# An audio tower layer on one core: queries turned in the projection, key sums moved into the exponentials, gating by four, and another order of the work

## The chip, the core and the metric

The kernel runs on one NeuronCore of a Trainium2 chip. The core has five engines with a queue of instructions each: TensorE (PE, matmuls and transposes), VectorE (DVE), ScalarE (ACT, activations and copies), GpSimd (POOL) and SyncE (SP, which issues DMAs). Each queue is worked off in order; an instruction waits for semaphores that other queues raise. The metric is the device time of one execution in microseconds (us), as the median of the runs.

## What is computed

32 sequences of 121 positions (S) with 128 channels (C), all in float32. A context-5 projection with relu and batch normalisation gives h; attention and a mixture of experts are added to it, each on a layer norm of h:

```python
q = jax.nn.relu(q)
k = jax.nn.relu(k)
k_sum = k.sum(axis=-1, keepdims=True)
attn = jnp.einsum('bhnd,bhmd->bhnm', q, k) / (k_sum + EPS)      # 8 heads of 16
attn = jax.nn.softmax(attn, axis=-1)
out = jnp.einsum('bhnm,bhmd->bhnd', attn, v)
...
gate_probs = jax.nn.softmax(x @ gate_w.T, axis=-1)
top_v, top_i = jax.lax.top_k(gate_probs, TOP_K)                 # 4 of 16 experts
routed = routed + combine[:, e:e + 1] * _mlp(x, re_w1[e], re_b1[e], re_w2[e], re_b2[e])   # 128 -> 512 -> 128, gelu
shared = shared + _mlp(x, se_w1[j], se_b1[j], se_w2[j], se_b2[j])   # two of them, on every token
```

The sum of the keys at position n divides row n of the scores, so that each row of the scores has one divisor per head.

## The kernel before

The kernel is written by hand, engine by engine, with semaphores; the order of the work on each engine is the order of the code. It has six stages.

1. Loads, the context projection, batch normalisation and the first layer norm.
2. The attention loop. `slots(slot, -4, -13)` calls each engine's `slot(i)`; in it every block `if lives(i - k)` does one step for sequence `b = i - k`, so that one pass of the loop works at some ten sequences at different steps. On PE, for one sequence: transpose the normalised rows (line 662), project the keys twice, once for the even and once for the odd heads with the other heads' weights zero (L612, `wk` is two matrices), project queries and values together (L639, 256 columns), sum the keys by head (L681, two matmuls), transpose the scaled queries (L634), scores (L655: four matmuls of 32 contraction rows and 242 columns, both parities at once), transpose the probabilities of two halves of four heads (L620, L674), multiply with the values (L690, L593), transpose and project the output (L645, L667, L601), and after the second layer norm transpose the row (L606) and multiply with the gate (L626). DVE adds the query bias (L1172), takes the reciprocal of the key sums and scales the queries' relu with it (L1125); its maxima (L1084) go to ACT as the bias of the exponentials (L846).
3. Gating on DVE (`gating`, L1021 to L1077): the four largest logits of each token, their experts, a running count by expert, and each token's row in a table sorted by expert (`slot_u`). It goes by groups of eight sequences (GS = 8); three groups are meant to go beside the attention loop, from DVE's slot 19 on, the fourth behind it. PE counts across positions (`ranks`, three small matmuls, and `totals`). POOL then writes every token's row four times to DRAM (`ordered`) by indirect DMA (`scatter`, L472), 128 of them.
4. The shared experts, in eight chunks of four sequences: `up` (L583, eight matmuls of 484 columns) with gelu on ACT (L836), `down` (L714, 32 matmuls), and DVE adds the result (`add_shared`, L1183). Of chunk 0 six `up` come while the attention loop runs out.
5. The tables of the tiles: from `totals` DVE works out the tails (`tail_u`) and which expert and which row each of 136 tiles of 128 rows has (L1194 to L1211), and then the gate weights, in three steps between DVE and ACT (`gates`, L913 to L916). ACT's queue has `gates` behind the gelus of chunk 2 and ahead of those of chunk 3.
6. The routed experts, tile by tile (L741, L750, L761), with the rows read back from `ordered`, and the sum.

A PE bank for scores is free again when both halves' exponentials of the sequence before are done: `after(pe, s_exp[0], b)`, `after(pe, s_exp[1], b)` ahead of L655. `up` waits until the gelu four matmuls earlier has read its bank.

## Time and profile before

| | |
|---|---|
| median of 3 runs | 691.98 us (690.2 to 695.64) |
| the profiled execution: its own time | 694.53 us |
| its span, first to last instruction | 692.7 us |
| PE busy | 636.6 us, 92% |
| ACT busy | 385.9 us, 56% |
| POOL busy | 339.0 us, 49% |
| DVE busy | 334.3 us, 48% |
| mean granted clock of TensorE | 0.94 of full |

The shares are means over stages of quite different make, so that each stage is to be read by itself: the views used are the timeline of one engine (each row a start, a busy time, a line and the tensors, with the idle time before it and what ended it in brackets) and the table of stretches. A matmul of float32 that isn't a transpose stands as two records, so that four matmuls are x8. A row of the table of stretches has the stretch, its length, the busy us of PE, PEld (the weight loads), DVE, ACT and POOL with the number of instructions, the granted clock of TensorE as a share of full, the share of the DMA engines and GB/s. The ends of matmuls are modelled and overlap the next start; what a group costs is read from one start to the next.

### The profile page before, as it was taken

The page shows a single profiled execution, that of the slowest core. Times are in us where ns is not written, and L with a number is a line of the kernel's source. Part 1 is how long each engine was busy: PE and PEld are TensorE (multiplying, and loading weights), DVE is VectorE, ACT ScalarE, POOL GpSimd, SP SyncE. Part 2 cuts the span into 40 slices and gives each one's busy share as a digit, 9 for nine tenths or more (in the row PEclk, how much of TensorE's full clock was granted, in tenths as well). Part 3 has the DMA queues.
Part 4 walks back from the last instruction along what each step waited for, and adds up shares of the span by engine and source line. Part 5 has one row for each costly group of instructions (what it writes and reads, how often), then busy time and mean ns, then how long its engine had stood idle before and what let it go on. Part 6 is the DMA issues. An engine that isn't in the chain of part 4 may idle for free.

```text
span 692.7 us, 17679 instructions
## 1 busy us (share of the span) xinstructions
PE 636.6 (92%) x4770; PEld 511.4 (74%) x4771; DVE 334.3 (48%) x1159; ACT 385.9 (56%) x1240; POOL 339.0 (49%) x404
## 2 busy tenths in 40 slices
PE   4779999999998699999989999999999999999497
PEld 1457777777775376776789999999999999899232
DVE  1536777798874546320034444444444444444143
ACT  2738988888873414534435555555555555555254
POOL 1069600003778778777714444444444444444354
PEclk9659999999985779999999999999999999999699
DMA  8990000000111132111122222222222222210697
GB/s 183 331 256 3 3 1 3 3 1 19 47 48 48 45 74 72 44 46 48 47 66 75 67 59 66 61 61 64 63 63 61 64 63 61 64 52 31 147 248 195
DMA packets 53721, 51.15 MB, mean 74 GB/s; under 512 B 11136, under 2 KB 43233, under 8 KB 53617
## 3 DMA queue, kind: packets, MB, share of 16 engines
q1 hardware_dynamic: 42874, 33.26, 19.3%
q0 software_dynamic: 10496, 16.95, 8.2%
q8 instruction: 34, 0.56, 0.4%
q14 instruction: 38, 0.31, 0.2%
q10 hardware_dynamic: 279, 0.07, 0.1%
HBM read 31.34 MB, written 21.00 MB: 76 GB/s over the span
## 4 chain that ended last, share of the span: by engine, by line
PE 85%; DMA 5%; DVE 3%; issue 2%; SPq 2%; ACT 2%; POOL 0%; DVEq 0%; ACTq 0%
PE ps L761 21%; PE ps L750 18%; PE ps L714 8%; PE ps L583 8%; PE ps L655 3%; DMA w_all<-results 3%; PE ps L639 2%; PE ps L612 2%; PE ps L674 2%; PE ps L741 2%; PE ps L601 2%; PE ps L620 2%; PE ps L593 2%; SPq L425 2%; PE ps L645 2%
## 5 line engine op out<-in xcount | busy, mean ns | idle before, releaser
L931 ACT ACTIVATE hg_t<-ps,w_flat 128x128 f32<-128x128 f32 x544 | 155.0, 368 | 142.3 <-PE ps L750 141.2
L495 POOL DMA_INDIRECT results<-pad_v,xg x136 | 135.0, 993 | 164.6 <-DVE pad_v L1266 161.9
L761 PE MATMUL ps<-w_all,hg_t 128*128 x1088 | 154.2, 285 | 8.7 <-issue 6.5
L472 POOL DMA_INDIRECT ordered<-store,slot_u x128 | 135.3, 1057 | 36.9 <-issue 35.7
L761 PEld LDWEIGHTS ps<-w_all,hg_t 128*128 128x128 f32 x1088 | 131.8, 191 | 24.8 <-issue 22.1
L750 PE MATMUL ps<-w_flat 128*128 128x128 f32 x1088 | 144.3, 276 | 0.8 <-DVE w_flat L1259 0.8
L750 PEld LDWEIGHTS ps<-w_flat 128*128 128x128 f32 x1088 | 132.2, 192 | 1.4 <-DVE w_flat L1259 1.0
L1248 DVE COPY w_flat<-w_all 128x516 f32 x136 | 59.9, 440 | 71.9 <-issue 71.9
L1266 DVE COPY pad_v<-ps 128x128 f32<-128x128 f32 x136 | 39.6, 291 | 93.2 <-PE ps L761 92.9
L836 ACT ACTIVATE act_t<-ps,cols_sb 128x484 f32<-128x484 f32 x64 | 41.8, 664 | 61.8 <-PE ps L583 55.7
L846 ACT ACTIVATE w_flat<-ps,top_s 121x121 f32<-121x121 f32 x256 | 71.2, 374 | 0.1
L714 PEld LDWEIGHTS ps<-w_sb,act_t 128*121 128x121 f32 x512 | 59.6, 189 | 4.5 <-issue 4.0
L714 PE MATMUL ps<-w_sb,act_t 128*121 128x128 f32 x512 | 60.1, 279 | 0.0
L583 PE MATMUL ps<-xt_all,w_sb 128*128 128x484 f32 x128 | 58.3, 606 | 0.0
L467 POOL COPY store<-ids_u 121x4 uint32<-121x4 uint32 x32 | 6.8, 212 | 83.7 <-DVE slot_u L1077 83.4
L453 POOL TENSOR_SCALAR store<-y_all,mean,rstd 121x128 f32<-121x128 f32 x32 | 25.6, 801 | 36.5 <-ACT bq_all L831 36.5
L583 PEld LDWEIGHTS ps<-xt_all,w_sb 128*128 128x128 f32 x128 | 24.8, 202 | 24.0 <-issue 23.1
L1084 DVE TENSOR_REDUCE top_s<-ps 121x4 f32<-121x484 f32 x64 | 39.2, 654 | 2.0 <-PE ps L655 1.9
L854 ACT COPY w_flat<-ps 121x484 f32<-121x484 f32 x64 | 36.9, 577 | 5.7 <-PE ps L674 3.9
L1183 DVE SCALAR_TENSOR_TENSOR y_all<-ps,y_all 121x512 f32<-121x512 f32 x8 | 5.5, 692 | 71.2 <-PE ps L714 71.2
L1259 DVE COPY w_flat<-ps 128x128 f32<-128x128 f32 x136 | 38.2, 281 | 2.1 <-issue 1.7
L741 PE MATMUL ps<-wide_sb,xg 128*128 128x128 f32 x136 | 37.1, 274 | 0.0
(179 smaller groups left out, 828.3 us busy)
## 6 DMA issues: line engine op xcount, KB each, us to landing
xg<-ordered SPq DMA_DIRECT2D x136, 64.5 KB
w_all<-results SPq DMA_DIRECT2D x8, 896.0 KB
w_all<-re_w SPq DMA_DIRECT2D x4, 1024.0 KB, 8.2
w_all<-re_w SPq DMA_DIRECT2D x16, 256.0 KB, 7.1
results<-pad_v,xg POOLq DMA_INDIRECT x136
ordered<-store,slot_u POOLq DMA_INDIRECT x128, 2.5
y<-y_all SPq DMA_DIRECT2D x8, 224.0 KB
w_flat<-xT SPq DMA_DIRECT2D x6, 187.5 KB
```

The source lines that it names most:

```text
L472: pool.indirect_dma_start(ordered, bass.IndirectOffsetOnAxis(ap=slot_u[:, k, b:b + 1], axis=0), x2_rows[:, b, :], None).then_inc(sorted_in ...
L495: pool.indirect_dma_start(results, bass.IndirectOffsetOnAxis(ap=xg_ids[:, t % U, C:C + 1], axis=0), yg[:, t % R, :], None).then_inc(yg_out ...
L583: nc.tensor.matmul(ps[:, fb % banks, 0:CW], w1_sb[:, e, fb * P:(fb + 1) * P], xt_all[:, bass.ts(c, CB), :], start=True, stop=True).then_in ...
L714: mm = nc.tensor.matmul(ps[0:S, bank, s * C:(s + 1) * C], act_t[:, e, fb, s * S:(s + 1) * S], w2_sb[:, e, fb, :], start=(e == 0 and fb == ...
L741: nc.tensor.transpose(ps[:, 6 + q % 2, 0:TS], xg[:, q, 0:C], ident).then_inc(xg_psum, 1)
L750: mm = nc.tensor.matmul(ps[:, 2 + q % 2, fb * TS:(fb + 1) * TS], w_t[:, q % 4, fb * P:(fb + 1) * P], xg_t[:, q % 4, :], start=True, stop=True)
L761: mm = nc.tensor.matmul(ps[:, 4 + r % 2, 0:C], hg_t[:, r % 4, fb, :], w_all[:, e, at:at + C], start=(fb == 0), stop=(fb == FB - 1))
L836: nc.scalar.activation(act_t[:, e, fb, :], ps[:, fb % banks, 0:CW], ACT.Gelu, bias=column("b1", e * FB + fb)).then_inc(f1_sb, 1)
L846: e = nc.scalar.activation(prob[:, b % 2, half, n, :], ps[0:S, h // G, h % G * S:(h % G + 1) * S], ACT.Exp, bias=top_s[:, b % 4, h:h + 1])
L931: g = nc.scalar.activation(hg_t[:, q % 4, fb, :], ps[:, 2 + q % 2, fb * TS:(fb + 1) * TS], ACT.Gelu, bias=w_t[:, q % 4, F + fb:F + fb + 1])
L1248: v.tensor_copy(w_t[:, r % 4, :], w_all[:, e, 0:WU]).then_inc(w_t_sb, 1)
L1266: v.tensor_copy(yg[:, r % R, :], ps[:, 4 + r % 2, 0:C]).then_inc(yg_sb, 1)
```

## The change

- Queries: the key projection has one matrix, and the queries are projected turned (channel by position), so that the transpose of the queries and their copy go. ACT makes two copies of the relu'd queries, one with the odd heads' channels zeroed and one with the even heads' (a column `parity` as the scale). The scores become eight matmuls of 121 columns; the sum of the keys is one matmul.
- Key sums: the scores are no longer divided on the query's side. DVE multiplies the four maxima of each half with the reciprocal of the key sums (`scale_max`, twice a sequence), and ACT takes the reciprocal as the scale of the exponential. The bias addition and the scaling of the queries on DVE go.
- Gating: groups of four (GS = 4), eight of them, the first begun at DVE's slot 14; groups 0 to 4 have their counts in the loop, 5 to 7 behind it. `ranks` has two matmuls.
- Scatters: the id column of a group of four is written while the group before or behind is being scattered; scatters of two neighbouring groups take turns.
- Shared chunk 0: its eight `up` and its `down` in four parts stand in the last slots of the attention loop, and two `up` of chunk 1. `totals` stands behind the `up` of chunk 2.
- The order of the blocks in `slot` is another on PE, ACT and DVE.

```diff
-    GS = 8
-    HALF = 4
+    GS = 4
     CAP = N + TS
     NULL_AT = E * CAP
     SPARE = 16
     WU = F + FB
-    FIRST_G = 8
-    IN_LOOP = 3
-    AHEAD = 6
+    GATE_AT = 14
+    NG = B // GS
+    RANK_B = GATE_AT + GS - 6
+    IN_LOOP = (B - 1 - RANK_B) // GS + 1
...
+        def up_bank(c, n):
+
+            return (6, 0, 1, 2, 3, 6, 0, 1)[n] if c == 0 else (n + 2) % 4
...
+            units = [(q, k) for n in range(-1, NG) for q, k in ((n + 1, 0), (n, 2), (n + 1, 1), (n, 3)) if 0 <= q < NG]
+            early = [k > 0 and n > 0 and units[n - 1][0] != q for n, (q, k) in enumerate(units)] + [False]
+            for n, (q, k) in enumerate(units):
+                if not early[n]:
+                    write_ids(q, k)
                 pool.wait_ge(ids_set, n + 1)
-                for u in range(HALF):
-                    scatter(n, u)
-                    if u == HALF - 2 and (n + 1) % (2 * K) != 0:
-                        write_ids(n + 1)
+                for u in range(GS):
+                    if u == GS - 1 and early[n + 1]:
+                        write_ids(*units[n + 1])
+                    scatter(q, k, u)
...
+            def up(c, n):
+
+                e, fb = n // FB, n % FB
+                if c > 0:
+                    pe.wait_ge(f1_sb, c * SH * FB + n - 3)
...
+                    nc.tensor.matmul(ps[0:S, MD, KS_AT:KS_AT + H], k_t[:, b % 4, :], head_of, start=True, stop=True).then_inc(ks_psum, 1)
...
+                    nc.tensor.matmul(ps[:, MA, 0:S], wk, xlnt[:, b % 2, :], start=True, stop=True)
+                    nc.tensor.matmul(ps[:, MA, S:2 * S], wq, xlnt[:, b % 2, :], start=True, stop=True).then_inc(k_psum, 1)
...
+                    nc.tensor.matmul(ps[0:S, MD, V_AT:V_AT + C], xlnt[:, b % 2, :], wv, start=True, stop=True).then_inc(v_psum, 1)
...
+                    for g in range(G):
+                        for j in range(P // HP):
+                            rows_j = slice(HP * j, HP * j + HP)
+                            mm = nc.tensor.matmul(ps[0:S, j, g * S:(g + 1) * S], q_t[rows_j, b % 4, g, :], k_t[rows_j, b % 4, :],
+                                                  start=True, stop=True)
+                    mm.then_inc(s_psum, 1)
...
+                    down(0, 1)
+                if i == B + 9:
+                    down(0, 2)
+                    pe.wait_ge(ranked, IN_LOOP + 1)
+                if i == B + 10:
+                    down(0, 3)
+                if i == B + 11:
+                    up(1, 0)
+                    up(1, 1)
...
+            def totals():
+                pe.wait_ge(ranked, NG)
+                pe.wait_ge(before_ok, NG + 1)
+                nc.tensor.matmul(ps[0:S, MD, 0:E], every, before_now[:, NG, :], start=True,
+                                 stop=True).then_inc(totals_psum, 1)
+
+            for c in range(1, PRE):
+                for n in range(2 if c == 1 else 0, SH * FB):
+                    up(c, n)
+                    if c == 1 and n == FB - 1:
+                        pe.wait_ge(lg_sb, NCH)
+                        ranks(NG - 2)
+                if c == 2:
+                    totals()
                 for s in range(CB):
-                    for e in range(SH):
-                        if s == 0:
-                            if e == 0:
-                                after(pe, shared_sb, c - 1, 10 ** 6)
-                            pe.wait_ge(f1_sb, c * (SH * FB) + (e + 1) * FB)
-                        for fb in range(FB):
-                            mm = nc.tensor.matmul(ps[0:S, bank, s * C:(s + 1) * C], act_t[:, e, fb, s * S:(s + 1) * S],
-                                                  w2_sb[:, e, fb, :], start=(e == 0 and fb == 0),
-                                                  stop=(e == SH - 1 and fb == FB - 1))
-                mm.then_inc(f2_psum, 1)
-
-            def totals():
-                pe.wait_ge(before_ok, B // GS + 1)
-                nc.tensor.matmul(ps[0:S, 7, 0:E], every, before_now[:, B // GS, :], start=True,
-                                 stop=True).then_inc(totals_psum, 1)
-
-            for c in range(PRE):
-                for n in range(AHEAD if c == 0 else 0, SH * FB):
-                    if c == 0 and n == SH * FB - 1:
-                        for g in range(IN_LOOP, B // GS):
-                            ranks(g, 6)
-                        totals()
-                    up(c, n // FB, n % FB)
-                down(c)
+                    down(c, s)
+                if c == 1:
+                    pe.wait_ge(ranked, NG - 1)
+                    ranks(NG - 1)
...
-                                                 bias=top_s[:, b % 4, h:h + 1])
+                                                 bias=top_s[:, b % 4, h:h + 1], scale=krec[:, b % 4, h:h + 1])
...
+                    nc.scalar.activation(k_t[:, b % 4, :], ps[:, MA, 0:S], ACT.Relu, bias=column("bk"))
+                    for g in range(G):
+                        cp = nc.scalar.activation(q_t[:, b % 4, g, :], ps[:, MA, S:2 * S], ACT.Relu, bias=column("bq", g),
+                                                  scale=column("parity", g))
+                    cp.then_inc(k_sb, 1)
...
+                if i in (B + 6, B + 7):
+                    for n in range(3) if i == B + 6 else range(3, SH * FB):
+                        gelu(0, n)
...
+                def scale_max(b, half):
+                    of = slice(4 * half, 4 * half + 4)
+                    dve.wait_ge(s_max[half], b + 1)
+                    dve.wait_ge(ks_rec, b + 1)
+                    v.tensor_tensor(top_s[:, b % 4, of], top_s[:, b % 4, of], krec[:, b % 4, of],
+                                    ALU.mult).then_inc(s_top[half], 1)
...
+            def gating(i):
+                g, step = (i - GATE_AT) // GS, (i - GATE_AT) % GS
                 if step == 0:
+                    if 0 <= g - 1:
+                        if g - 1 >= IN_LOOP:
+                            add_before(g - 1)
+                        spread(g - 1)
+                    if 0 <= g < NG:
+                        maxima(g)
                 elif step == 1:
+                    if 0 <= g - 1:
+                        find_slots(g - 1)
+                    if 0 <= g < NG:
+                        places(g, 0, 3)
+                elif 0 <= g < NG:
+                    if step == 2:
+                        places(g, 3, 4)
+                        picks(g)
+                    else:
+                        count_up(g)
...
-            then(v.tensor_tensor(tail_at[:, :], total[:, :], region_at, ALU.add))
-            then(v.tensor_scalar(tail_at[:, :], tail_at[:, :], 1.0, None, ALU.add))
+            then(v.tensor_scalar(tail_at[:, :], total[:, :], 1.0, None, ALU.add))
             v.tensor_copy(tail_u[:, :], tail_at[0:1, :]).then_inc(totals_ok, 1)
             add_shared(0)
+            then(v.tensor_tensor(total[:, :], total[:, :], region_at, ALU.subtract))
```

How this stands in the queues, at three places. PE in one slot of the attention loop (`wide_sb` holds the fixed matrices, `hg_t` the turned keys, `xlnt` the turned rows; in the last brackets of a row: partitions x columns, and how many). Before:

```order
L634 MATMUL ps<-wide_sb,q_row 128x121
L639 MATMUL ps<-wide_sb,xlnt 121x256
L645 MATMUL ps<-wide_sb,o_pad 121x128 x2
L655 MATMUL ps<-hg_t,q_t 121x242 x4
L662 MATMUL ps<-wide_sb,store 128x121
L667 MATMUL ps<-wide_sb,onorm 128x121
L674 MATMUL ps<-wide_sb,w_flat 121x121 x4
L681 MATMUL ps<-wide_sb,hg_t 121x8 x2
```

Now:

```order
L656 MATMUL ps<-wide_sb,store 128x121
L661 MATMUL ps<-wide_sb,hg_t 121x8
L666 MATMUL ps<-xlnt,wide_sb 128x121
L667 MATMUL ps<-xlnt,wide_sb 128x121
L673 MATMUL ps<-wide_sb,w_flat 121x121 x4
L682 MATMUL ps<-wide_sb,xlnt 121x128
L688 MATMUL ps<-wide_sb,o_pad 121x128 x2
L700 MATMUL ps<-hg_t,q_t 121x121 x8
L707 MATMUL ps<-wide_sb,onorm 128x121
L718 MATMUL ps<-wide_sb,w_flat 121x121 x4
L727 MATMUL ps<-wide_sb,xt_all 121x16
```

The query transpose (L634 before) has gone, values are 128 columns instead of 256 for values and queries, the key sum is one matmul, and the scores are eight matmuls of 121 columns instead of four of 242.

ACT where the attention loop runs out, with the semaphores that each waits for (L836 before and L861 now are chunk 0's gelus; L891/L893 and L893/L895 are the logarithm and exponential of the last second layer norm). Before:

```order
L904 COPY o_t<-ps 128x121 [waits pr_psum,o_t_psum]
L866 COPY xt_all<-ps 128x121 [waits x2t_psum]
L891 ACTIVATE rstd<-var_all,eps_col 121x4 [waits var2]
L893 ACTIVATE rstd<-rstd 121x4 [waits ln2_log]
L836 ACT_TABLE_LOAD
L836 ACTIVATE act_t<-ps,cols_sb 128x484 [waits f1_psum]
```

Now:

```order
L861 ACT_TABLE_LOAD
L861 ACTIVATE act_t<-ps,cols_sb 128x484 [waits f1_psum] x3
L910 COPY o_t<-ps 128x121 [waits pr_psum,o_t_psum]
L926 COPY xt_all<-ps 128x121 [waits x2t_psum]
L861 ACTIVATE act_t<-ps,cols_sb 128x484 [waits f1_psum] x5
L893 ACT_TABLE_LOAD
L893 ACTIVATE rstd<-var_all,eps_col 121x4 [waits var2]
L895 ACT_TABLE_LOAD
L895 ACTIVATE rstd<-rstd 121x4 [waits ln2_log]
L926 COPY xt_all<-ps 128x121 [waits x2t_psum] x4
L861 ACT_TABLE_LOAD [waits f1_psum]
```

The gelus of chunk 0 stand ahead of the last layer norm's logarithm now, and each of logarithm, exponential and the next gelu has a table load of its own.

PE behind the attention loop (L583 and L591 are `up`, L714 and L604 `down`, L721 and L741 `totals`, the small ones between are `ranks`). Before, chunk 0's last `up` to the end of chunk 1:

```order
L546 MATMUL ps<-rank,wide_sb 121x16
L547 MATMUL ps<-before_now,wide_sb 121x16
L548 MATMUL ps<-wide_sb 121x16
L583 MATMUL ps<-xt_all,w_sb 128x484
L546 MATMUL ps<-rank,wide_sb 121x16
L547 MATMUL ps<-before_now,wide_sb 121x16
L548 MATMUL ps<-wide_sb 121x16
L721 MATMUL ps<-before_now,wide_sb 121x16
L583 MATMUL ps<-xt_all,w_sb 128x484
L714 MATMUL ps<-w_sb,act_t 121x128 x32
L583 MATMUL ps<-xt_all,w_sb 128x484 x8
L714 MATMUL ps<-w_sb,act_t 121x128 x32
```

Now, from chunk 1 to chunk 3's `up`:

```order
L546 MATMUL ps<-before_now,wide_sb 121x16
L591 MATMUL ps<-xt_all,w_sb 128x484 x4
L604 MATMUL ps<-w_sb,act_t 121x128 x32
L545 MATMUL ps<-rank,wide_sb 121x16
L546 MATMUL ps<-before_now,wide_sb 121x16
L591 MATMUL ps<-xt_all,w_sb 128x484 x8
L741 MATMUL ps<-before_now,wide_sb 121x16
L604 MATMUL ps<-w_sb,act_t 121x128 x32
L591 MATMUL ps<-xt_all,w_sb 128x484 x8
```

`totals`, which stood ahead of chunk 0's `down`, now stands between the `up` and the `down` of chunk 2.

## Rows read from the trace of the kernel before

**Rows 1.** the stretch 80 to 100 us: busy PE, PEld, DVE, ACT, POOL; clock; DMA
```profile
80.00:100.00 20.00, 19.58 (x205) 14.67 (x205) 14.79 (x58) 17.53 (x66) 1.75 (x4) 1.00 0.01 2
```

**Rows 2.** timeline of PE, one attention slot: start, us, line, out<-in, records
```profile
121.60 0.30 PE L634 MATMUL ps<-wide_sb,q_row 121*128 121x121 f32 x1
121.74 0.60 PE L639 MATMUL ps<-wide_sb,xlnt 128*121 128x256 f32 x2
122.37 0.45 PE L645 MATMUL ps<-wide_sb,o_pad 128*121 128x128 f32 x2
122.75 0.69 PE L655 MATMUL ps<-hg_t,q_t 32*121 32x242 f32 x8
123.36 0.32 PE L662 MATMUL ps<-wide_sb,store 121*128 121x121 f32 x1
...
124.05 0.49 PE L681 MATMUL ps<-wide_sb,hg_t 128*121 128x8 f32 x4
...
124.47 0.41 PE L690 MATMUL ps<-w_flat,pad_v 121*32 121x121 f32 x8
```

**Rows 3.** timeline of PE: the score matmuls of sequences 0, 21, 30 and 31
```profile
46.98 1.18 PE L655 MATMUL ps<-hg_t,q_t 32*121 32x242 f32 x8
...
153.24 0.69 PE L655 MATMUL ps<-hg_t,q_t 32*121 32x242 f32 x8
...
202.53 0.69 PE L655 MATMUL ps<-hg_t,q_t 32*121 32x242 f32 x8
...
209.50 1.18 PE L655 MATMUL ps<-hg_t,q_t 32*121 32x242 f32 x8
```

**Rows 4.** timeline of PE: tail of the gating, shared chunks, first tile
```profile
243.83 0.59 PE L546 MATMUL ps<-rank,wide_sb 121*121 121x16 f32 x2 [5.70 <-DVE rank L1058]
...
247.45 9.01 PE L714 MATMUL ps<-w_sb,act_t 128*121 128x128 f32 x64
...
256.30 6.66 PE L583 MATMUL ps<-xt_all,w_sb 128*128 128x484 f32 x16
...
351.68 0.38 PE L741 MATMUL ps<-wide_sb,xg 128*128 128x128 f32 x2
```

**Rows 5.** two stretches of the drain, columns as in rows 1
```profile
204.00:208.00 4.00, 4.00 (x33) 3.53 (x31) 2.72 (x8) 2.59 (x10) 3.08 (x4) 0.50 0.19 50
...
240.00:244.00 4.00, 0.17 (x1) 0.17 (x2) 3.83 (x24) 0.00 (x0) 3.20 (x5) 0.63 0.18 47
```

**Rows 6.** timeline of DVE: gating of the last eight sequences, then totals
```profile
239.48 0.70 DVE L1027 MAX8 top<-hg_t 121x8 f32<-121x16 f32 x8
...
245.38 0.29 DVE L1018 TENSOR_TENSOR within<-rank,ps 121x128 f32<-121x128 f32 x1 [1.38 <-PE ps L548]
...
247.64 0.17 DVE L1188 COPY total<-ps 121x16 f32<-121x16 f32 x1
```

**Rows 7.** timeline of DVE: tile tables and the first gate step
```profile
257.11 0.36 DVE L1194 TENSOR_SCALAR tiles_of<-total 121x16 f32<-121x16 f32 x1
...
270.20 0.69 DVE L1183 SCALAR_TENSOR_TENSOR y_all<-ps,y_all 121x512 f32<-121x512 f32 x1 [3.61 <-PE ps L714]
...
275.09 0.40 DVE L1215 TENSOR_TENSOR gate_v<-top 121x128 f32<-121x128 f32 x1
```

**Rows 8.** timeline of ACT: table loads, gelu and the gates' exponentials
```profile
226.67 1.28 ACT L836 ACT_TABLE_LOAD   x1
227.96 0.66 ACT L836 ACTIVATE act_t<-ps,cols_sb 128x484 f32<-128x484 f32 x1
...
278.60 0.63 ACT L913 ACTIVATE w_flat<-w_flat 121x512 f32<-121x512 f32 x1
...
281.66 0.31 ACT L916 ACTIVATE gate_v<-gate_v 121x128 f32<-121x128 f32 x1 [2.23 <-DVE gate_v L1224]
```

**Rows 9.** timeline of POOL: the first id copy and the last scatter
```profile
165.29 0.19 POOL L467 COPY store<-ids_u 121x4 uint32<-121x4 uint32 x1 [83.38 <-DVE slot_u L1077]
...
343.65 1.01 POOL L472 DMA_INDIRECT ordered<-store,slot_u  x1 [0.30 <-issue]
```

More of the change, by code:

```diff
@@ new lines, in down @@
+            def down(c, s):
+                bank = 4 + c % 2 if c else 6
+                if s == 0 and c == 0:
+                    pe.wait_ge(f1_sb, 6)
+                if s == 0 and c > 2:
+                    pe.wait_ge(shared_sb, c - 1)
+                for e in range(SH):
+                    if s == 0:
+                        pe.wait_ge(f1_sb, c * (SH * FB) + (e + 1) * FB)
+                    for fb in range(FB):
+                        mm = nc.tensor.matmul(ps[0:S, bank, s * C:(s + 1) * C], act_t[:, e, fb, s * S:(s + 1) * S],
+                                              w2_sb[:, e, fb, :], start=(e == 0 and fb == 0),
+                                              stop=(e == SH - 1 and fb == FB - 1))
+                if s == CB - 1:
+                    mm.then_inc(f2_psum, 1)
@@ new lines, in slot @@
+                if lives(i - 7):
+                    b = i - 7
+                    pe.wait_ge(p_t_sb[1], b + 1)
+                    pt0_free(i, "o", o=i - 7, a=i - 6, w=i - 7)
+                    for n in range(4):
+                        mm = nc.tensor.matmul(ps[HP * n:HP * n + HP, PT0, 1 * S:2 * S],
+                                              v_pad[:, b % 4, 4 + n, :], prob_t[:, b % 2, 1, n, :],
+                                              start=True, stop=True)
+                    mm.then_inc(pv_psum, 1)
@@ new lines, in slot @@
+                if i == B + 7:
+                    down(0, 0)
+                if i == B + 8:
+                    ranks(IN_LOOP)
+            slots(slot, -4, -12)
+            def totals():
[11 more added lines that the diff above has]
+                    totals()
+                for s in range(CB):
+                    down(c, s)
+                if c == 1:
+                    pe.wait_ge(ranked, NG - 1)
+                    ranks(NG - 1)
@@ L919, in _ @@
                 after(act, f2_psum, c, 10 ** 6)
-                for n in range(AHEAD - 1 if c == 0 else 0, SH * FB):
-                    gelu(c, n // FB, n % FB)
+                for n in range(SH * FB if c else 0):
+                    gelu(c, n)
                 if c == 2:
@@ new lines, in add_before, with maxima, places @@
+                v.tensor_tensor(within[:, :, :], rank[:, :, :].rearrange("s e b -> s b e"),
+                                ps[0:S, MD, RK_AT:RK_AT + E].unsqueeze(1).broadcast_to([S, GS, E]),
+                                ALU.add).then_inc(ranked, 1)
+            def maxima(g):
+                dve.wait_ge(lg_sb, g + 1)
+                for b in range(GS * g, GS * g + GS):
+                    v.max(out=top[:, b, :], in_=logits[:, b, :]).then_inc(top_sb, 1)
+            def places(g, lo, hi):
+                for b in range(GS * g + lo, GS * g + hi):
+                    dve.wait_ge(top_sb, b + 1)
+                    v.max_index(out=place[:, b, :], in_max=top[:, b, :], in_values=logits[:, b, :]).then_inc(place_sb, 1)
```

570 lines of the change are left out of this document (252 added, 318 removed).

## The prediction

> **What bounds the kernel now.** I read the stretches first, then PE's timeline through the attention loop, its end and the start of the tiles, and then the two engines on which PE waits there. In the attention loop PE is busy 19.58 of 20 us, ACT 17.53, DVE 14.79 [rows 1]: PE sets the pace, with ACT close behind. From the scores of sequence 0 to those of 21 a slot takes (153.24 - 46.98) / 21 = 5.06 us; from 21 to 30, where a first group is gated, (202.53 - 153.24) / 9 = 5.48 [rows 3]. The last scores start at 209.50, and chunk 1 of the shared experts starts at 256.30 [rows 3, 4]: 46.8 us in which the pipeline empties, at half the clock (granted 0.50, the 1.2 GHz level, [rows 5]), DVE gates eight sequences alone with PE idle for 5.70 us, and the clock falls again in that idle [rows 4, 5]. Seven chunks then take (351.68 - 256.30) / 7 = 13.63 us each, without a gap, and the tiles begin [rows 4]. They couldn't begin sooner: POOL's scatters run from 165.29 to 344.66 without a rest [rows 9], and the first tile's transpose comes 7.0 us behind the last. Two chains, PE's and POOL's, thus end together. From the tiles on nothing changes; the prediction is the start of the first tile.
>
> **Attention loop.** PE loses the query transpose (121.60 to 121.74: 0.14), one of two key-sum matmuls (half of 124.05 to 124.47: 0.21) and half of the values-and-queries matmul (half of 121.74 to 122.37: 0.31) [rows 2]. The scores stream as many columns as before, in eight matmuls instead of four. The old four take 0.61 (122.75 to 123.36); four matmuls of 121 columns beside each other take 0.41 (values, L690), so that eight are 0.61 if only columns count and 0.82 if each four pay anew: 0 to 0.21 more, and I take 0.2, by the L690 row, the nearest in size [rows 2]. The Trainium skill, "TensorE: Matmul & The Clock Gate", The mechanism, says that weight loads overlap running matmuls only where the row group differs; the second four use the first four's row groups, so by it the second round pays anew, and the sum stays. PE's slot becomes 5.06 - 0.66 + 0.2 = 4.6 us.
>
> ACT keeps its count: two relu'd queries and one keys' relu take the place of two keys' relus and a queries' copy, all of one size; the scale of an exponential is an operand as its bias is, and I count it at nothing (no row here shows it on an exponential). ACT's 17.53 / 20 x 5.06 = 4.4 us a slot [rows 1] is just under PE's 4.6. DVE loses two 121x128 operations and gains two of 121x4, which I count at nothing (a gain of 0.2 is possible): 14.79 / 20 x 5.06 = 3.7 [rows 1]. To that comes the gating. Eight sequences cost DVE 239.48 to 243.83 and 245.38 to 247.64, 6.6 us [rows 4, 6]. Four are half of it, 3.3, plus what doesn't shrink: eight group operations, of which a small one still takes 0.17 [rows 6]; 3.3 to 4.2, I take 3.6, over four slots 0.9. DVE then needs 4.6 too. Where three engines need 4.4 to 4.6 in a fixed order, the slot is longer than the largest. Before, the gating slots took 0.4 over the plain ones [rows 3], with one busy engine and two looser; I take the same, 5.0, between 4.6 and 5.5.
>
> DVE's gating starts with its slot 14, at sequence 10. The first scores come one slot earlier on PE, but behind three ACT operations: 0 to 5 us sooner, I take 2, to 45. Ten plain slots are 46, with 0.7 more for the cold start; 21 gating slots are 105. The last scores start at 197 instead of 209.5.
>
> **The drain.** PE's own work from there to chunk 1: eight `up`, 6.5; one `down`, 13.63 - 6.5 = 7.1 [rows 4]; some 1.7 slots of attention left, 8. That is 21.6, and the trace's 46.8 is the other end. Added waits: `up` 5 stands behind a table load of 1.28 and a gelu of 0.66 [rows 8], of which about 1.3 shows; `down` of chunk 0 needs all eight gelus, about 2 late; then the last layer norm: its logarithm and its exponential each stand behind a load of 1.28 now (the queue of ACT shows both, where before there was none), and the last four sequences' rows, their transposes and logits are queued on it: 2.6 and the chain's own 1.5. The next gelu's load falls beside `down`. Sum 29. The clock was at half through this stretch; now full matmuls fill it, but it also holds four waits, and I add 2 for a part at half (0 to 8). 31 instead of 46.8.
>
> The table loads are also where a page speaks against the change. In the trace the load lasts 1.28 and the gelu starts 0.01 later [rows 8]. The Trainium skill, "ScalarE: Activation LUTs", What ACT_TABLE_LOAD costs, adds a drain to the load, 2.66 in all; by that the two loads would be an estimated 5.3 and the drain 2.8 longer, and the trace does not show it.
>
> **The gates' chain, the step that gives time back.** `totals` moves from ahead of chunk 0's `down` to behind chunk 2's `up`; `gates` stays in ACT's queue ahead of chunk 3's gelus. From `totals` DVE has: three short operations, 0.6; `add_shared`, 0.7; one operation more than before, 0.2; then 257.11 to 275.49 less the wait of 3.61, 14.8 [rows 6, 7]. So ACT can start the gates' exponentials 16.3 us after `totals`; ACT, DVE, ACT take 278.60 to 281.97, 3.4; the load 1.28; the first gelu 0.66 [rows 8]: 21.7. PE meanwhile has chunk 2's `down`, 7.1, and four `up` of chunk 3, 3.25; the fifth waits for the first gelu's bank. It idles 21.7 - 10.4 = 11.3 us. Before, two chunks lay between, and PE never waited. After the 5.70 us of idle PE ran at half pace: a `down` of 9.01 instead of 7.1, and 3.6 us for what takes half [rows 4]; that is 3.7 more, and I put the same 3.6 behind this idle.
>
> **The others.** Scatters: the first slots are ready behind sequence 15's scores, at about 120, the second group four slots later, against 11 us of work: a wait of 9. Then 179 us as now (with skewing, less): 308, and 7 to the first rows: 315. The tails that SP writes hang on `totals`, which comes at about 249, as before. Both end ahead of the shared experts. Three pairs of `ranks` and `totals` add 1 to the shared chunks. The smaller constants and the missing bias row are under 1.
>
> **Sum.** 197 + 31 = 228 for chunk 1; 7 x 13.63 = 95.4; 11.3 + 3.6 + 1. The first tile starts at 339 instead of 351.7: 12.7 us less. The profiled execution took 694.53, so 682; the median lies 2.5 below it, so **679**.
>
> **Rivals.** (a) The three engines keep step at 4.6 in the gating slots and the drain runs at full clock: 21 x 0.4 + 2 = 10 less, 669. For it: the loop's blocks stand in another order on all engines, and the wait of PE on the logits may go. Against: no slack is left anywhere. (b) No idle at chunk 3, because DVE's chain runs faster or PE reaches `totals` sooner than I think: 15 less, 664. Against: each of its operations waits for the one before. (c) Lockstep: gating slots of 5.5 as now, and a drain at half clock, 37: 10.5 + 6 more, 695, within 1% of now. For it: the trace's own 5.48. (d) Slower: DVE's gating makes the bound. `scale_max` of the second half stands behind the addition that waits for the projection, and the next scores wait for its exponentials; a group's operations ahead of them push every later score. From 5.9 us a gating slot on it decides: at 6.1, 21 x 1.1 = 23 more, 702. Against: DVE needs 4.6 only. (e) The change doesn't do what it says: the scatters, still one every 1.3 us or so, bind the tiles. Only if they start no sooner than now is the time unchanged, and their start hangs on no more than group 0's slots.
>
> **How the numbers follow.** My forecast has 0.5 (672 to 686), (a) 0.17, (b) 0.05, (c) 0.18, (d) 0.08, (e) 0.02. The range leaves out (b), (d) and the end of (c): 667 to 692. About 1%, 7 us, is what a measurement of this kernel tells from no change. Faster by more than that: (a), (b) and nearly all of the forecast, 0.70; the same: (c), (e) and the forecast's edge, 0.22; slower 0.08.
>
> **What would show it.** Scores 4.6 apart early and 5.0 in the gating; the last at 197; no POOL wait at the tiles; three more table loads on ACT; PE idle for some 11 us in chunk 3 behind a gelu, and its clock down after it; the first tile at 339. I am wrong if the gating slots are not near 5.0, if the drain isn't near 31, or if that idle isn't there.

## The result, and the profile after

The changed kernel takes 698.9 us (median of 8 runs, 695.91 to 700.15) against 693.61 for the kernel before on the same chip: ratio 1.0067, 95% interval 1.0042 to 1.0093, slightly slower and not 12 to 15 us faster. Its profiled execution has a span of 697.0 us and took 699.13. Forecast and trace at the places that the sum went through:

| | forecast | trace after |
|---|---|---|
| first scores | 45 | 46.30 |
| slot, plain / gating | 4.6 / 5.0 | 5.20, every fourth 5.71 (mean 5.32) |
| last scores | 197 | 210.96 |
| last scores to chunk 1 | 31 | 34.1 (`down` at 251.53, less 6.5 for `up`) |
| idle of PE in chunk 3 | 11.3 | 10.91 |
| half clock behind it | 3.6 | 3.1 |
| last scatter ends | 308 | 323.2 |
| first tile | 339 | 355.09 |

14 of the 16 us by which the first tile was missed are there at the last scores. The fourth slot is not one of DVE's gating: it has the logarithm and the exponential of the layer norm on ACT, 0.53 us (205.37 to 205.90), and so have slots ahead of the gating (77.71). The timeline of PE in the changed kernel, first and last scores, chunk 1's `down`, `up` behind the gates and the first tile:

```profile
46.30 1.19 PE L700 MATMUL ps<-hg_t,q_t 32*121 32x121 f32 x16
...
210.96 0.70 PE L700 MATMUL ps<-hg_t,q_t 32*121 32x121 f32 x16 [0.31 <-ACT w_flat L871]
...
251.53 7.29 PE L604 MATMUL ps<-w_sb,act_t 128*121 128x128 f32 x64
...
287.11 6.51 PE L591 MATMUL ps<-xt_all,w_sb 128*128 128x484 f32 x8 [10.91 <-ACT act_t L861]
...
355.09 0.38 PE L767 MATMUL ps<-wide_sb,xg 128*128 128x128 f32 x2
```

The stretches of the attention loop (columns as in [rows 1]):

```profile
80.00:100.00 20.00, 18.23 (x220) 14.59 (x217) 13.56 (x56) 19.84 (x64) 1.61 (x3) 1.00 0.01 2
180.00:200.00 20.00, 18.39 (x213) 14.53 (x211) 16.71 (x77) 19.86 (x64) 16.09 (x19) 1.00 0.18 48
```

Against [rows 1] PE fell from 19.58 to 18.2 and ACT rose from 17.53 to 19.84: ACT is full, in plain slots as in gating ones, and DVE, on which rival (d) hung, isn't. The costliest groups of ACT between 100 and 200 us say why. Of the changed kernel (line, out<-in, shapes, count | busy us, mean ns of one):

```profile
L871 ACT ACTIVATE w_flat<-ps,top_s,krec 121x121 f32<-121x121 f32 x152 | 57.5, 488 | 0.0
...
L903 ACT ACTIVATE q_t<-ps,cols_sb 128x121 f32<-128x121 f32 x38 | 16.1, 509 | 0.0
L901 ACT ACTIVATE hg_t<-ps,cols_sb 128x121 f32<-128x121 f32 x18 | 7.5, 419 | 0.0
```

Of the kernel before, where the exponentials had the bias alone:

```profile
L846 ACT ACTIVATE w_flat<-ps,top_s 121x121 f32<-121x121 f32 x157 | 44.2, 372 | 0.0
```

The exponential went from 372 to 488 ns; the query relus, which have a bias and a scale too, take 509, the key relu with a bias alone 419. The ends of one record overlap the next start, so the price is read from starts. The timeline of ACT over one slot of the changed kernel:

```profile
193.19 1.53 ACT L871 ACTIVATE w_flat<-ps,top_s,krec 121x121 f32<-121x121 f32 x4
194.54 0.63 ACT L879 COPY w_flat<-ps 121x484 f32<-121x484 f32 x1
194.99 0.45 ACT L901 ACTIVATE hg_t<-ps,cols_sb 128x121 f32<-128x121 f32 x1
195.24 0.88 ACT L903 ACTIVATE q_t<-ps,cols_sb 128x121 f32<-128x121 f32 x2
195.92 0.36 ACT L910 COPY o_t<-ps 128x121 f32<-128x121 f32 x1
196.28 0.56 ACT L879 COPY w_flat<-ps 121x484 f32<-121x484 f32 x1
196.74 0.27 ACT L919 COPY xlnt<-ps 128x121 f32<-128x121 f32 x1
196.89 1.50 ACT L871 ACTIVATE w_flat<-ps,top_s,krec 121x121 f32<-121x121 f32 x4
198.24 0.29 ACT L926 COPY xt_all<-ps 128x121 f32<-128x121 f32 x1
198.38 1.53 ACT L871 ACTIVATE w_flat<-ps,top_s,krec 121x121 f32<-121x121 f32 x4
```

From 193.19 to 198.38 ACT never waits, 5.19 us. Two query relus take 195.92 - 195.24 = 0.68, and four exponentials 194.54 - 193.19 = 1.35. One slot of ACT in the kernel before:

```profile
92.96 0.26 ACT L899 COPY xlnt<-ps 128x121 f32<-128x121 f32 x1 [0.54 <-PE ps L662]
...
93.94 1.12 ACT L846 ACTIVATE w_flat<-ps,top_s 121x121 f32<-121x121 f32 x4
95.06 0.26 ACT L866 COPY xt_all<-ps 128x121 f32<-128x121 f32 x1
95.22 1.12 ACT L846 ACTIVATE w_flat<-ps,top_s 121x121 f32<-121x121 f32 x4
96.21 0.28 ACT L874 COPY q_t<-ps 128x121 f32<-128x121 f32 x1
96.36 0.64 ACT L881 ACTIVATE hg_t<-ps,cols_sb 128x121 f32<-128x121 f32 x2
96.86 0.60 ACT L854 COPY w_flat<-ps 121x484 f32<-121x484 f32 x1
```

The old exponentials take 1.12 from the first group's start to the copy behind it and 0.99 from the second group's to the next copy, together 2.11 a slot; now 2.70, or 0.59 more, 0.07 for each of eight. PE in the changed kernel, around the same slot:

```profile
189.67 0.70 PE L700 MATMUL ps<-hg_t,q_t 32*121 32x121 f32 x16
190.30 0.32 PE L707 MATMUL ps<-wide_sb,onorm 121*128 121x121 f32 x1
...
194.87 0.70 PE L700 MATMUL ps<-hg_t,q_t 32*121 32x121 f32 x16 [0.50 <-ACT w_flat L871]
```

PE waits 0.50 for the exponentials of the sequence before, since the scores have one set of banks. The drain and the gates, on ACT (the loads of the last layer norm, then the gates' exponentials) and in the stretch where PE idles:

```profile
232.78 1.28 ACT L893 ACT_TABLE_LOAD   x1
234.07 0.30 ACT L893 ACTIVATE rstd<-var_all,eps_col 121x4 f32<-121x4 f32 x1
234.39 1.28 ACT L895 ACT_TABLE_LOAD   x1
235.68 0.20 ACT L895 ACTIVATE rstd<-rstd 121x4 f32<-121x4 f32 x1
...
281.87 0.63 ACT L935 ACTIVATE w_flat<-w_flat 121x512 f32<-121x512 f32 x1 [14.12 <-DVE gate_v L1246]
```

```profile
280.00:284.00 4.00, 0.00 (x0) 0.00 (x0) 2.90 (x9) 0.83 (x2) 3.20 (x5) 0.50 0.39 99
```

ACT's queue stands 14.12 us at the gates with chunk 3's gelus behind them, PE has no bank to write, and the clock falls to its lower level (granted 0.50, 1.2 GHz). Four `up`, which take 3.25 us at full clock, then take 6.34 (287.11 to 293.45, where `down` starts), 3.1 more.

### The profile page after: what moved, and what is told of

Its sections match the earlier page's. It is cut to its first block, busy times and chain, and to the rows that moved or that the text cites. A ratio compares the mean times of both kernels' runs of the same rounds, so it can differ in the third digit from the quotient of the medians.

```text
span 697.0 us, 17965 instructions
## 1 busy us (share of the span) xinstructions
PE 619.7 (89%) x4936; PEld 505.5 (73%) x4937; DVE 331.5 (48%) x1195; ACT 414.1 (59%) x1242; POOL 337.7 (48%) x404
## 3 DMA queue, kind: packets, MB, share of 16 engines
q1 hardware_dynamic: 42874, 33.20, 19.3%
## 4 chain that ended last, share of the span: by engine, by line
PE 64%; ACT 19%; issue 6%; DMA 4%; DVE 4%; SPq 2%; POOL 0%; ACTq 0%; DVEq 0%
PE ps L787 21%; PE ps L776 17%; ACT w_flat L871 9%; PE ps L591 8%; PE ps L604 7%; DMA w_all<-results 3%; PE ps L767 2%; ACT q_t L903 2%; SPq L425 2%; ACT w_flat L879 2%; PE ps L515 1%; DMA w_flat<-xT 1%; ACT o_t L910 1%; ACT xt_all L926 1%; ACT hg_t L901 1%
## 5 line engine op out<-in xcount | busy, mean ns | idle before, releaser
L871 ACT ACTIVATE w_flat<-ps,top_s,krec 121x121 f32<-121x121 f32 x256 | 95.8, 485 | 0.3 <-DVE top_s L1127 0.3
L591 PE MATMUL ps<-xt_all,w_sb 128*128 128x484 f32 x128 | 59.8, 613 | 12.3 <-ACT act_t L861 12.3
L861 ACT ACTIVATE act_t<-ps,cols_sb 128x484 f32<-128x484 f32 x64 | 41.1, 665 | 45.4 <-PE ps L591 40.1
L604 PEld LDWEIGHTS ps<-w_sb,act_t 128*121 128x121 f32 x512 | 59.3, 189 | 4.7 <-issue 2.9
L604 PE MATMUL ps<-w_sb,act_t 128*121 128x128 f32 x512 | 60.4, 279 | 1.3 <-ACT act_t L861 1.3
L591 PEld LDWEIGHTS ps<-xt_all,w_sb 128*128 128x128 f32 x128 | 24.6, 203 | 36.1 <-issue 21.3
L1119 DVE TENSOR_REDUCE top_s<-ps 121x4 f32<-121x484 f32 x64 | 42.1, 658 | 6.6 <-PE ps L700 6.4
```

The costliest lines, as they stand in the source:

```text
L591: nc.tensor.matmul(ps[:, up_bank(c, n), 0:CW], w1_sb[:, e, fb * P:(fb + 1) * P], xt_all[:, bass.ts(c, CB), :], start=True, stop=True).then ...
L604: mm = nc.tensor.matmul(ps[0:S, bank, s * C:(s + 1) * C], act_t[:, e, fb, s * S:(s + 1) * S], w2_sb[:, e, fb, :], start=(e == 0 and fb == ...
L871: e = nc.scalar.activation(prob[:, b % 2, half, n, :], ps[0:S, h // G, h % G * S:(h % G + 1) * S], ACT.Exp, bias=top_s[:, b % 4, h:h + 1], ...
L1119: v.tensor_reduce(top_s[:, b % 4, 4 * half:4 * half + 4].rearrange("s (j g) -> s j g", g=G), ps[0:S, 2 * half:2 * half + 2, 0:G * S].rearr ...
```

## The experiments

Ratios are to the kernel before on the same chip. The experiments ran on four chips, so two that ran on different chips are compared by their ratios and by the places in their traces.

**1. The scale operand taken from the exponentials.**

```diff
-  bias=top_s[:, b % 4, h:h + 1], scale=krec[:, b % 4, h:h + 1])
+  bias=top_s[:, b % 4, h:h + 1])
...
-  v.tensor_tensor(top_s[:, b % 4, of], top_s[:, b % 4, of], krec[:, b % 4, of],
+  v.tensor_tensor(scaled_top[:, b % 4, of], top_s[:, b % 4, of], krec[:, b % 4, of],
```

> The exponentials lose their scale operand; the queries' maxima are still multiplied by the reciprocal key sums on VectorE, but into a tile that nobody reads, so the softmax is not divided by the key sums, and every engine keeps its count of instructions. Theory (the scale operand's price makes ScalarE the bound): the exponentials fall from a mean of 485 ns to about 372, four of them from 1.36 us start to start to about 1.1, ScalarE loses about 0.6 us a slot, the scores come 4.65 to 4.8 us apart instead of 5.2, the last ones near 198 instead of 211, and the time is 682 to 688. Rival 1 (the order of the three engines sets the pace, whatever one of them costs): still about 5.1 a slot, 694 to 699. Rival 2 (VectorE's gating is the next bound at once): plain slots 4.7, gating slots 5.2, 696.

685.46 us, ratio 0.9889 (0.9847 to 0.9931). The plain slots fell from 5.20 to 4.62; of four gating slots two are 4.61 and two 5.24 and 5.32, mean 4.95. The last scores start at 199.00 (forecast 197), the first tile at 339.86 (forecast 339), though the idle in chunk 3 is still 10.76. PE in this kernel, and the stretch of one plain slot (columns as in [rows 1]):

```profile
199.00 0.70 PE L701 MATMUL ps<-hg_t,q_t 32*121 32x121 f32 x16
...
339.86 0.38 PE L768 MATMUL ps<-wide_sb,xg 128*128 128x128 f32 x2
```

```profile
163.88:168.50 4.62, 4.62 (x59) 3.70 (x58) 4.24 (x18) 4.47 (x17) 3.42 (x5) 1.00 0.15 41
```

So the operand's price is what the forecast lacked, and rivals 1 and 2 of the expectation fall. PE has no gap in this slot and ACT has one: without the price PE sets the pace again. Eight exponentials take 2.03 here (165.98 to 167.00 and 167.15 to 168.16); against these the price is 0.67 a slot, 0.08 for each; the 1.12 of the first group in the kernel before holds some 0.1 of something else, which was not looked into.

**2. The scale kept, the bias dropped.**

```diff
-  bias=top_s[:, b % 4, h:h + 1], scale=krec[:, b % 4, h:h + 1])
+  scale=eps_col[:, 0:1])
```

> The exponentials keep a scale operand read from memory (one column of a tiny constant) and lose the bias operand, so the attention weights are uniform. If a scale from memory has a price of its own: a mean near 485 ns and scores 5.2 us apart, as in the changed kernel. If what costs is a second operand read from memory, whichever it is: near 372 ns, scores 4.65 to 4.8 apart, as without the scale.

685.4 us, in a single run. The exponentials between 100 and 195 us, in ACT's groups of this kernel:

```profile
L871 ACT ACTIVATE w_flat<-ps,eps_col 121x121 f32<-121x121 f32 x154 | 43.8, 382 | 0.0
```

382 ns with a scale from memory, 372 with a bias from memory, 488 with both. It isn't the scale that costs but the second operand, and the slots are 4.61 as in the first experiment.

**3. The operand added to the kernel before.**

```diff
-  bias=top_s[:, b % 4, h:h + 1])
+  bias=top_s[:, b % 4, h:h + 1], scale=every[:, 0:1])
```

> The kernel before, with a scale operand of ones read from memory on the exponentials: the price alone, the output unchanged. Theory: the exponentials go from 372 to about 485 ns, ScalarE from 4.4 to 5.0 or 5.2 us a slot, level with TensorE's 5.06 or just over it: slots 5.1 to 5.3, time 0 to 8 us more than before (694 to 701). Rival (the 485 comes from where the scores lie in PSUM or who reads beside them): still about 372, time unchanged.

708.77 us, ratio 1.023 (1.0195 to 1.0266): more than expected. ACT's group, two neighbouring scores on PE and ACT's idle between them, in this kernel:

```profile
L846 ACT ACTIVATE w_flat<-ps,top_s,wide_sb 121x121 f32<-121x121 f32 x143 | 53.8, 478 | 0.0
```

```profile
121.02 0.45 PE L645 MATMUL ps<-wide_sb,o_pad 128*121 128x128 f32 x2 [0.38 <-ACT q_t L874]
121.40 0.69 PE L655 MATMUL ps<-hg_t,q_t 32*121 32x242 f32 x8
...
127.05 0.69 PE L655 MATMUL ps<-hg_t,q_t 32*121 32x242 f32 x8
```

```profile
122.37 0.26 ACT L899 COPY xlnt<-ps 128x121 f32<-128x121 f32 x1 [0.53 <-PE ps L662]
```

478 ns in another kernel with other data, so the price goes with the operand. But the slot grew by the whole 0.59, from 5.06 [rows 3] to 5.65, although ACT had 0.54 us of idle a slot in the kernel before (the row at 92.96), and it still has it (0.53). That idle is a wait for a transpose which PE does behind the scores, and PE in turn waits ahead of the scores for a copy that stands behind ACT's exponentials (0.38 in the row of L645): the idle lies in a loop, a ring of steps on the two engines in which each waits for the one before, and is no slack. The scatters, started later, then bind the tiles as well: the first tile waits 0.8 us for its rows, to 366.6.

**4. The scale taken from the query relus.**

```diff
-  ACT.Relu, bias=column("bq", g), scale=column("parity", g))
+  ACT.Relu, bias=column("bq", g))
```

> The two query activations of a slot lose their scale operand (the parity column), keeping the bias column, so the queries are no longer masked; the exponentials keep both operands. Theory (every activation that reads a second operand from memory pays for it, and ScalarE is the bound): two of them take 0.50 us instead of 0.67 start to start, the slot 5.03 instead of 5.20, the time 5 to 6 us less than the changed kernel, 693. Rival (only the exponentials pay): still 0.67 for two, 698 to 699.

695.73 us, ratio 1.0016 (0.9988 to 1.0045): some 3 us less than the changed kernel, but the attention loop gives none of it: from the first scores to the last it takes 164.62 us (45.97 to 210.59) against 164.66. Of the 2.5 us at the first tile (352.61), 2.3 lie in the drain, 31.8 against 34.1, which the edit doesn't touch: the granted clock is 1.00 through it here, and 0.61 in two stretches of it in the changed kernel. The plain slots stay at 5.20; the later slots with the logarithm and exponential of the layer norm fall from 5.71 to 5.54. ACT in this kernel:

```profile
173.04 0.63 ACT L879 COPY w_flat<-ps 121x484 f32<-121x484 f32 x1
...
173.73 0.70 ACT L903 ACTIVATE q_t<-ps,cols_sb 128x121 f32<-128x121 f32 x2
...
174.77 0.56 ACT L879 COPY w_flat<-ps 121x484 f32<-121x484 f32 x1 [0.16 <-PE ps L718]
...
178.24 0.63 ACT L879 COPY w_flat<-ps 121x484 f32<-121x484 f32 x1
```

The two relus now take 0.62 instead of 0.68, the copy behind them is shorter too, and ACT is idle 0.16 for the transposes of the second half's probabilities. My theory was incomplete here: a second bound of the same length stands beside ACT's own work. It is a loop: last exponential done (173.04), scores on PE, transposes on PE, their copy on ACT (174.77, 1.73 later), eight exponentials with a copy between (to 178.24, 3.47): 5.20. Both bounds hold the eight exponentials, which is why experiments 1 and 2 lowered both at once.

**5. The attention output's copy on VectorE** (with the two edits of 7 and 8).

```diff
-  nc.scalar.copy(o_t[:, b % 2, :], ps[:, PT0, 0:S]).then_inc(o_t_sb, 1)
+  v.tensor_copy(o_t[:, b % 2, :], ps[:, PT0, 0:S]).then_inc(o_t_sb, 1)   # b = i - 6, behind scale_max(b, 0)
```

> As the last one, and the copy of the turned attention output moves from ScalarE to VectorE, behind the first half's scaled maxima. Theory: ScalarE loses 0.27 to 0.31 us a slot and is still the bound, slots 4.9 instead of 5.2, 31 of them 8 to 9 us, time 673 to 675; the scatters (end near 320) then stand level with the shared experts. Rival 1 (VectorE, which needs 4.3 in a gating slot and gets 0.25 more, binds the gating slots): half of it, 678. Rival 2 (the copy comes too late for the projection on VectorE): slower than without the move, 684 or more.

686.76 us, ratio 0.9887 (0.9847 to 0.9928): no gain over 684.83 (0.9859) without the move on the same chip. Plain slots stay at 5.21 though ACT has less to do; the copy isn't in the loop. PE now waits for VectorE's copy, 11 times and 3.3 us in all between 120 and 200 us, in plain slots too; one such row is

```profile
172.27 0.41 PE L623 MATMUL ps<-w_flat,pad_v 121*32 121x121 f32 x8 [0.29 <-DVE o_t L1143]
```

The gating slots grew to 5.45 and 5.83; that these waits are why is not shown.

**6. The scores in two halves**, alone with the gates at chunk 3; with experiment 5; and with the copy of experiment 9 as well.

```diff
-  for j in range(P // HP):          # after s_exp[0] and s_exp[1]
+  for j in (0, 1):                  # after s_exp[0]
...
+  for j in (2, 3):                  # after s_exp[1], behind the transposes of L718
```

> The gates at chunk 3, and the scores in two halves: the first half's eight matmuls wait only for the first half's exponentials of the sequence before, the second half's stand behind the transposes of that sequence's second half of probabilities. This opens the loop that two runs pointed to (ScalarE's last exponential, scores, transposes on TensorE, their copy on ScalarE, eight exponentials: 5.20 us), which is there because the scores have one set of banks. Theory: two bounds of the same length stood side by side, this loop and ScalarE's own work of 5.16 us a slot, so opening the loop alone changes next to nothing, slots 5.15 to 5.2, time 682 to 686 as with the gates alone (684). Rival (the loop alone is the bound): slots 4.9 to 5.0, 676 or less. Rival (the scores take longer in halves and TensorE pays it): over 687.

> The split scores, the gates at chunk 3, one table load less in the drain, and the attention output's copy on VectorE. Theory: both bounds are now lowered, ScalarE to 4.9 us a slot, the loop open: slots 4.9 to 5.0 instead of 5.2, time 675 to 679. Rival (something else holds 5.2): 684 to 687, as when the copy alone was moved.

> As the last one, and the copy of the turned second-norm rows also moves from ScalarE to VectorE. Theory: ScalarE falls to 4.75 us a slot, VectorE rises to 4.1 in plain slots and 4.9 in gating ones: slots 4.75 plain, 4.9 to 5.0 gating, time 671 to 677. Rival (VectorE's fixed order now holds the scores' maxima up): slots over 5.0, slower than the last one.

709.26, 705.22 and 705.9 us, ratios 1.022 (1.0148 to 1.0291), 1.0172 (1.0109 to 1.0234) and 1.0189 (1.0126 to 1.0251). All three forecasts missed; the rival named for the first, that PE pays, fits all of them. PE in the first of them, the two halves:

```profile
186.28 0.68 PE L700 MATMUL ps<-hg_t,q_t 32*121 32x121 f32 x8
...
187.66 0.68 PE L727 MATMUL ps<-hg_t,q_t 32*121 32x121 f32 x8
```

Each half takes as long (0.69 and 0.61 to the next starts, 186.97 and 188.27) as the whole did (190.30 - 189.67 = 0.63). The slots became 5.4 to 5.7, the gating ones over 6, with PE busy 19.1 to 19.3 of 20 us between 180 and 200. These runs so say nothing on the two bounds of experiment 4.

**7. The gates' exponentials behind chunk 3's gelus.**

```diff
-  if c == 2:
+  if c == 3:
       gates()
```

> The gates' exponentials stand behind chunk 3's gelus instead of chunk 2's; nothing else is moved. Theory: TensorE's idle of 10.9 us in chunk 3 and the 3.25 us at half clock behind it go, since VectorE's part of the gates' chain is done at about 282 and the exponentials aren't queued before about 295; the first tile starts near 341 instead of 355, time about 685. Rival 1: the idle moves with the gates to chunk 4 (the last product of the gates takes too long), time 695 to 699. Rival 2: the scatters, which end at 323, bind the tiles, first tile 331 to 345 with a wait on POOL ahead of it, 685 to 690.

684.2 us, ratio 0.9885 (0.9848 to 0.9923). Chunk 3's `up` go without a gap, and the first tile starts at 338.75 instead of 355.09:

```profile
270.63 6.66 PE L591 MATMUL ps<-xt_all,w_sb 128*128 128x484 f32 x16
...
338.75 0.38 PE L767 MATMUL ps<-wide_sb,xg 128*128 128x128 f32 x2
```

Of the 16.3 us, 10.9 are the idle and 3.1 the half clock; the other 2.2 were there before chunk 1 (its first `up` at 241.43 against 243.59, with a higher clock in the drain), which the edit doesn't touch. By the medians, of two chips, it is 14.7, by the ratios 12.6. The scatters don't bind at 338.75.

**8. One table load in the drain instead of two** (with edit 7): the set that holds both functions is loaded ahead of the wait for the last variances.

```diff
+  if b == B - 1:
+      nc.scalar.preload_act_table_set("natural_log_exp_and_others")
   act.wait_ge(var2, b // CB + 1)
```

> The gates at chunk 3, and in the drain the set of tables that holds both the logarithm and the exponential is loaded once, ahead of the wait for the last four variances, so that one of the two loads goes and the other starts sooner. Theory: the drain's chain through the last layer norm gives back up to 2.5 us, chunk 1 starts 1 to 2.5 us sooner, time 682 against 684 with the gates alone. Rival (TensorE has other work in that stretch): unchanged, 684.

684.83 us, ratio 0.9859 (0.9818 to 0.99): not to be told from experiment 7 (0.9885; the intervals overlap), and neither is chunk 1's first `up` (241.39 against 241.43). From chunk 0's first `down` to the counts behind it PE takes 4.68 us instead of 5.53, but the drain began at a lower clock in this profile; inconclusive, and under a microsecond by the traces.

**9. The copy that is in the loop moved** (with edit 7): the turned rows of the second norm are copied by VectorE.

```diff
-  nc.scalar.copy(xt_all[:, b, :], ps[:, PT1, 0:S]).then_inc(x2t_sb, 1)
+  v.tensor_copy(xt_all[:, b, :], ps[:, PT1, 0:S]).then_inc(x2t_sb, 1)    # b = i - 10, behind bn_stats
```

> The gates at chunk 3, and the copy of the turned second-norm rows, which stands between ScalarE's two groups of exponentials (0.14 us there), moves to VectorE. Theory (two bounds side by side: ScalarE's own 5.16 us and the loop of scores, transposes, copy and exponentials of 5.20, both of which hold this copy): slots 5.05 instead of 5.20, 4 to 5 us less than with the gates alone, 679 to 681. Rival (ScalarE's work may be taken away anywhere without effect, as the attention output's copy): 684. Rival (VectorE's copy delays the maxima): 685 or more.

678.44 us, ratio 0.9787 (0.9762 to 0.9812), 14.3 us faster than the kernel before and the fastest of all. The eight exponentials now follow each other without the copy, and the first tile comes at 334.65. ACT and PE in this kernel:

```profile
179.43 2.87 ACT L871 ACTIVATE w_flat<-ps,top_s,krec 121x121 f32<-121x121 f32 x8
```

```profile
334.65 0.38 PE L767 MATMUL ps<-wide_sb,xg 128*128 128x128 f32 x2
```

Plain slots are 5.03, about as forecast: the 0.14 us taken from the loop counts in full, where 0.27 taken beside it (experiment 5) counted for nothing. ACT is then without a gap again (5.03 of 5.03 between 150.97 and 156.00). While gating goes on, one slot in four grows to 5.43, in which PE waits 0.17 for VectorE's `onorm`, and the one with the layer norm's logarithm and exponential only falls to 5.6, so that the last scores start just 1.7 us sooner than in experiment 7 (209.36). More comes in the drain: chunk 1's first `up` starts 27.9 us after the last scores instead of 30.4. In experiment 7's kernel the last five gelus of chunk 0 stand behind this copy in ACT's queue, which waits 1.91 us there for a transpose of PE (to 228.14), and PE then waits 1.29 for the gelus and 0.63 for the last layer norm; with the copy moved both of these waits of PE are gone, and one of 0.79 for VectorE's copy comes in their place.

**10. Experiments 5, 8 and 9 together**, and on PE the transposes of L718 ahead of L707 (in words):

```diff
-  o_t_psum transpose (b = i - 7), then the transposes of p_t_psum[1] (b = i - 6)
+  the transposes of p_t_psum[1] (b = i - 6), then o_t_psum transpose (b = i - 7)
```

> The last one with the attention output's copy on VectorE too, one table load less in the drain, and TensorE's transposes of the second half's probabilities ahead of that of the attention output (0.16 us less in the loop). Theory: loop 4.9 us, ScalarE 4.75, slots 4.9 to 5.0 in plain slots, VectorE 4.8 in gating ones; time 674 to 678. Rival (VectorE's fixed order binds the gating slots at 5.3 or more): 680 or more.

687.33 us, ratio 0.9928 (0.9901 to 0.9954): the rival, and more of it than expected, since the plain slots are 5.31 as well. In a plain slot PE waits for VectorE's copy of the attention output (14 times between 120 and 200 us), and in some of the gating slots also for the scaled attention output `onorm` (4 times), ahead of the transposes that were moved:

```profile
180.31 0.41 PE L623 MATMUL ps<-w_flat,pad_v 121*32 121x121 f32 x8 [0.26 <-DVE o_t L1139]
...
184.69 0.65 PE L712 MATMUL ps<-wide_sb,w_flat 121*121 121x121 f32 x4 [0.45 <-DVE onorm L1199]
```

Which of the edits makes the 5.31 was not taken apart.

## Why the prediction was wrong

**The step that failed** is in the part on the attention loop: "the scale of an exponential is an operand as its bias is, and I count it at nothing (no row here shows it on an exponential)". It measured 0.07 us for each of eight, 0.59 a slot. The relus of queries and keys, which I had taken to be "all of one size" as the copy and relus they replace, went from 0.65 (96.21 to 96.86) to 0.93 (194.99 to 195.92), 0.06 of it the scale; the row at 96.21 had shown that the copy was the smaller, 0.15 against 0.25 for a relu. A slot of ACT is then 5.19, by its timeline, and no longer "just under PE's 4.6". From the first scores to the last the loop took 164.7 us where the sum had 151.7, and the first scores came 1.3 later: 14 us at the last scores, of the miss of 16 at the first tile. No bound was put on the unknown price, and so the range didn't hold it either. The time itself was missed by 20: the sum took 2.5 us off for the median, which in this kernel lies only 0.2 below the profiled execution, and some 1.5 more lie behind the first tile and outside the span.

**The structure behind it.** The slot was worked out as the largest of three engines' sums. The runs show a loop across PE and ACT beside them, because the scores have one set of banks: 5.20 in the changed kernel, next to ACT's own 5.19. With the price taken out neither binds: PE is busy for all of a plain slot's 4.62 (experiment 1), so that the 4.6 forecast for it was right, but with some luck in its terms. The scores cost 0.63 (0.70 in that slot) where I took 0.81: the second four didn't pay anew. The rest of PE's slot took 3.92 where the sum left 5.06 - 0.61 - 0.66 = 3.79. The loop also explains why a cost on ACT that was "close behind" came through whole in the kernel before (experiment 3).

**What held.** With the price gone, plain slots are 4.62 and gating slots 4.95 against 4.6 and 5.0 (the first ten, in which the pipeline fills, took 49.4 us against 46.7), and the first tile 339.86 against 339; that it comes so near is luck, since the last scores and the drain are 2.0 and 1.4 late and the idle and the half clock 0.5 and 1.9 short. Even so the time was 685.46 and not 679, for the 2.5 us and the stretch behind the first tile as above. The drain was 34.1 against 31, well below the 46.8 before. In two stretches of it (224 to 228 and 232 to 236 us) the granted clock was 0.61; with 1.00 throughout, in experiment 7's kernel, it is 31.8, so that 2.3 are the clock, for which the sum had 2, and the waits and work are 31.8 where it had 29. One load less there moved chunk 1 by nothing that can be told. The idle in chunk 3 was 10.91 against 11.3, with the mechanism as told, and experiment 7 takes it away with the half clock behind it. The scatters ended at 323 against 308, still ahead of the tiles. The rivals (d), 702, and (c), 695, had nearly the right time by other causes: (d) had the wrong engine, and (c) had lockstep and a drain at half clock, where ACT was the cause.

So the change itself did what it says: PE's slot fell to the 4.6 counted as soon as ACT allowed it, and the drain gave 12.7 us (46.8 to 34.1). The gates' order took 14 of them back, and the operand took the loop's gain.

The new table loads look like the old one: the first starts 0.01 behind the last gelu (229.88 + 2.89 = 232.77), lasts 1.28, and the logarithm starts at 234.07, 0.01 later. The rule that a table load pays a drain beyond its own 1.28 us (the Trainium skill, "ScalarE: Activation LUTs", What ACT_TABLE_LOAD costs) isn't borne out by them either.

## What to carry to other kernels

Price an operand that an instruction hasn't had before as unknown, with both ends in the range, above all when it stands in the group with the most instructions of an engine that is a tenth from full. Where a buffer is single, add up the loop that goes through it across engines before taking the largest engine's sum: an engine's idle inside such a loop is no slack, and only work taken out of the loop counts. And when a chain of another engine's small steps is moved later, look at what stands behind its consumer in that queue: moving the consumer one chunk further back was worth 14 us in the trace here.

## What the runs showed of the hardware

- An ACT instruction of 121x121 with a bias and a scale both read from memory takes 464 to 489 ns as a mean record, by kernel, against 372 to 382 with either alone; from start to start it takes 0.07 to 0.08 us more (experiments 1 to 3). A relu of 128x121 takes 0.03 more (experiment 4).
- Eight score matmuls of 121 columns on four groups of 32 contraction rows take 0.63 us, as long as four of 242 columns (0.61, [rows 2]); four of 121 on two groups take 0.61 to 0.69 (experiment 6). The groups work beside each other, and halving their number saves nothing.
